# Graph kernel on one Trainium2 core: setup reordered with keys first, checks between rounds, batches of eight one-hots, 32-column target sums and constants in PSUM

## The diff under test

The diff does the following. Names of lines are those of the kernel before where they exist there.

1. **Keys first.** The six passes that make the keys in natural order now stand directly behind the table copies; the integer tables, `dense_idx` and `key` follow. The checks, the signs and the digits are split into eleven pieces, of which one runs on DVE after each of the rounds 1 to 11. The zeroing of `junk` is gone.
2. **A third row buffer.** The second and fourth load go to a second place in `u_sb` and `x_sb`. The second load is issued right behind the first; the wait for `digits_made` moves to the first load that goes to the arena (load 5).
3. **One-hots.** `HB` is 8. No batch is made in chunk 0; the 196 batches are spread over the other 253 rounds.
4. **Target sums in 32 columns.** The target's one-hot has 32 columns instead of 128. A one-hot of five columns (`SPAN`) for the position within the window stands beside the 98 of the source and is scaled by the same activation, which now has 103 columns; it takes the place of `block_w`. The second product of PE has weights of 32 columns, 5 columns to multiply with, and goes to one of four groups of 32 partitions in turn. At the end DVE copies 392 columns out and PE turns them with four small products.
5. **Constants in PSUM.** `iota_f`, `earlier` and `prior` are copied to PSUM bank 7 before the rounds, and the one-hots and the comparisons with the mask read them there.

The diff, cut to its core:

```diff
-HB = 4
+HB = 8
+QUART = 32
+SPAN = P // QUART + 1
...
-    hot_hi = carve(2, HB, NB)
-    hot_hw = carve(2, HB, NB)
-    hot_dst = carve(2, HB, P)
+    hot_hi = carve(2, HB, NB + SPAN)
+    hot_hw = carve(2, HB, NB + SPAN)
+    hot_dst = carve(2, HB, QUART)
...
-    row_at = [(u_sb, 0), (x_sb, 0)], [(arena, 0), (arena, STREAMS * ROW)]
+    row_at = [(u_sb, 0, ROW), (x_sb, 0, ROW)], [(arena, 0, ROW), (arena, STREAMS * ROW, ROW)], [(u_sb, STREAMS * ROW, FIRST_ROW), (x_sb, STREAMS * ROW, FIRST_ROW)]
...
+    row_in = [rows_at[2 if n % 2 and c == 0 else n % 2] for n, (c, i, m) in enumerate(LOADS)]
...
     def hots_upto(rnd):
-        return (rnd + 1) * HOT_BATCHES // ROUNDS
+        return max(0, rnd + 1 - CHUNKS[0][0]) * HOT_BATCHES // (ROUNDS - CHUNKS[0][0])
...
         load_rows(0)
-        act.wait_ge(digits_made, 1)
         load_rows(1)
...
                 act.wait_ge(rows_done, rnd + 1)
+                if load + 2 == FIRST_ARENA:
+                    act.wait_ge(digits_made, 1)
                 load_rows(load + 2)
...
+        copy_turned(0, dst_f)
+        copy_turned(1, src_f)
+        copy_turned(2, w_tab[:, :])
+        r = slice(0, QB - 1)
+        link(v.tensor_scalar(key_nf[:, r], dst_nf[:, r], float(GROUP), None, ALU.is_ge))
...
+        dve.sem_inc(key_made, 1)
...
-        link(v.tensor_tensor(block_w[:, :, 1], dst_f, w_tab[:, :], ALU.mult))
-        link(v.tensor_tensor(block_w[:, :, 0], w_tab[:, :], block_w[:, :, 1], ALU.subtract))
...
+        iota_ps = banks[:, 7, 0:P]
+        prior_ps = banks[:, 7, P:3 * P]
+        earlier_ps = banks[:, 7, 2 * P:3 * P]
+        v.tensor_copy(iota_ps, iota_f[:, :])
+        link(v.tensor_copy(prior_ps, prior[:, :]))
...
-                return v.tensor_tensor(to, iota_f[:, 0:size].unsqueeze(1).broadcast_to([P, HB, size]), digit[:, at].unsqueeze(2).broadcast_to([P, HB, size]), ALU.is_equal)
-            is_digit(hot_hi[:, n % 2], src_hi, NB)
+                return v.tensor_tensor(to, iota_ps[:, 0:size].unsqueeze(1).broadcast_to([P, HB, size]), digit[:, at].unsqueeze(2).broadcast_to([P, HB, size]), ALU.is_equal)
+            is_digit(hot_hi[:, n % 2, :, 0:NB], src_hi, NB)
+            is_digit(hot_hi[:, n % 2, :, NB:NB + SPAN], dst_step, SPAN)
             is_digit(hot_lo[:, n % 2], src_lo, P)
-            is_digit(hot_dst[:, n % 2], dst_lo, P).then_inc(hots_made, 1)
+            is_digit(hot_dst[:, n % 2], dst_lo, QUART).then_inc(hots_made, 1)
...
-                    last = v.scalar_tensor_tensor(junk[:, s, 0:2 * P], keys[:, s, e], key[:, t:t + 1], prior[:, :], ALU.is_equal, ALU.mult, accum_out=same_before[:, t - SUM_TILES:t - SUM_TILES + 1])
+                    last = v.scalar_tensor_tensor(junk[:, s, 0:2 * P], keys[:, s, e], key[:, t:t + 1], prior_ps, ALU.is_equal, ALU.mult, accum_out=same_before[:, t - SUM_TILES:t - SUM_TILES + 1])
...
+            if rnd == 1:
+                signs()
+            if rnd == 2:
+                count_outside()
...
+            if rnd == 10:
+                dst_steps()
+            if rnd == 11:
+                read_bad()
...
-                b0 = BASE[col // 2] // P
+                s0 = BASE[col // 2] // QUART
...
-                last = mm(banks[:, 5, b0:b0 + 2], hot_dst[:, n % 2, t, :], block_w[:, col, :], start=False, stop=end, skip_group_check=True)
+                at = t % 4 * QUART
+                last = mm(banks[at:at + QUART, 5, s0:s0 + SPAN], hot_dst[:, n % 2, t, :], hot_hw[:, n % 2, t, NB:NB + SPAN],
+                          start=False, stop=end, tile_position=(0, at), skip_group_check=True)
...
+        pe.wait_ge(quarters_set, 1)
+        pe.wait_ge(deg_copied, 1)
+        for r in range(4):
+            last = mm(banks[r * QUART:(r + 1) * QUART, 6, P:P + NB], quarters, deg_sums.rearrange("p (b r) -> p r b", r=4)[:, r, :],
+                      start=True, stop=True, tile_position=(0, r * QUART), skip_group_check=True)
```

More of the change, by code:

```diff
@@ L1065, in fast @@
     FULL = (QB - 1) * P
-    assert TILES * P >= E and 0 < REST < GE and QF >= FULL
+    assert 4 * QUART == P and HB % 4 == 0 and TILES * P >= E and 0 < REST < GE and QF >= FULL
     RUNS = window_starts(E, N, NT - P)
@@ L1452, in fast @@
     LOADS = [(c, i, min(LOAD_ROUNDS[near], n - i)) for c, (n, near) in enumerate(CHUNKS) for i in range(0, n, LOAD_ROUNDS[near])]
+    row_in = [rows_at[2 if n % 2 and c == 0 else n % 2] for n, (c, i, m) in enumerate(LOADS)]
+    assert CHUNKS[0][1] == 0 and all(near for n, near in CHUNKS[1:])
+    FIRST_ARENA = min(n for n, z in enumerate(row_in) if z is rows_at[1])
     LOADED = [0] * len(LOADS)
@@ L1909, in setup_dve @@
             size, near = CHUNKS[c]
-            keys, weights = row_in[load % 2]
+            keys, weights = row_in[load]
             if not near:
```

160 lines of the change are left out of this document (95 added, 65 removed).

## What the kernel has to compute

```python
def _L0_gnn_ref(feat, edge_weight, src, dst):
    s = jnp.concatenate([src, loop]); d = jnp.concatenate([dst, loop])
    w = jnp.concatenate([edge_weight, jnp.ones((n,), feat.dtype)])
    deg_out = jax.ops.segment_sum(w, s, num_segments=n)
    deg_in = jax.ops.segment_sum(w, d, num_segments=n)
    wn = w * inv_sqrt_out[s] * inv_sqrt_in[d]
    # ten times:
    agg = jax.ops.segment_sum(h[s] * wn[:, None], d, num_segments=n)
    h = (1.0 - ALPHA) * agg + ALPHA * feat_0
x = _layernorm(x + _L0_gnn_ref(x, edge_weight, src, dst), axis=-1)
x = _layernorm(x + _L1_gnn_ref(x, edge_attr_64, edge_index, ...), axis=-1)   # attention over the edges
```

## Baseline

| | us |
|---|---|
| median of 3 runs | 10065.58 (10062.63 to 10071.41) |
| span of the profiled execution, first to last instruction | 10063.8 |
| setup until the first gather of the run (L1634) | 1734.1 |
| POOL busy over the span | 7343.7 (73%) |
| PE busy over the span | 8794.6 (87%) |
| DVE busy over the span | 5147.9 (51%) |
| ACT busy over the span | 5554.1 (55%) |

### Profiler output for the unedited kernel

The page is one execution under the profiler, slowest core; times in us unless marked ns, Lnnn a source line. Parts: engine busy times, 40 slices in busy tenths (PEclk is TensorE's granted clock), DMA queues, the critical chain, the costliest instruction groups (busy, mean ns, idle before and its releaser), DMA issues.

```text
span 10063.8 us, 145017 instructions
## 1 busy us (share of the span) xinstructions
PE 8794.6 (87%) x50360; PEld 5055.3 (50%) x50360; DVE 5147.9 (51%) x14830; ACT 5554.1 (55%) x7215; POOL 7343.7 (73%) x7701
## 2 busy tenths in 40 slices
PE   5899992999999999999999999999999866666665
PEld 5899991333333333333333333333333565556665
DVE  8788881444444444444444443444434455566666
ACT  1233331777777777777777787777877511111111
POOL 5677777777777777777777777777777377777776
PEclk5555555999999999999999999999999767767677
DMA  8982322999999999999999999999989565555554
GB/s 298 388 331 72 77 70 66 345 347 311 347 312 345 348 310 349 310 346 348 309 346 311 347 346 309 348 308 348 344 310 342 181 163 144 144 144 144 143 143 119
DMA packets 1378009, 2669.57 MB, mean 265 GB/s; under 512 B 683776, under 2 KB 713379, under 8 KB 1377270
## 3 DMA queue, kind: packets, MB, share of 16 engines
q1 hardware_dynamic: 958006, 2245.72, 62.7%
q0 software_dynamic: 248000, 261.74, 10.9%
q10 hardware_dynamic: 171264, 152.74, 5.3%
HBM read 2426.96 MB, written 232.42 MB: 264 GB/s over the span
## 4 chain that ended last, share of the span: by engine, by line
PE 42%; POOL 36%; issue 13%; DVE 5%; DMA 3%; ACT 1%; SPq 0%; DVEq 0%; POOLq 0%; ACTq 0%
PE banks L2299 29%; POOL arena L1634 19%; POOL arena L1648 15%; PE banks L2268 5%; PE banks L2350 3%; DVE arena L1897 2%; PE banks L2269 2%; POOL dense L1610 2%; DVE arena L1930 1%; PE banks L2343 1%; DMA arena<-node_rows,src_idx 1%; DMA x_sb<-in_edge_weight_dram 1%; PE banks L2377 1%; ACT arena L1682 1%; DMA u_sb<-key_rows 0%
## 5 line engine op out<-in xcount | busy, mean ns | idle before, releaser
L1634 POOL DMA_INDIRECT arena<-node_rows,src_idx x4800 | 4582.1, 955 | 1581.5 <-issue 1453.7
L1703 ACT ACTIVATE arena<-arena 128x1024 f32<-128x1024 f32 x4900 | 4761.8, 1044 | 1506.4 <-DMA arena<-dense 1349.3
L2299 PE MATMUL banks<-arena,u_sb 128*64 128x512 f32 x11760 | 2610.8, 595 | 209.7 <-ACT arena L1703 209.4
L2299 PE MATMUL banks<-arena 128*64 128x512 f32 x12240 | 2714.4, 595 | 19.6 <-ACT arena L1703 19.4
L1648 POOL DMA_INDIRECT arena<-kv_rows,src_idx x1568 | 1502.2, 958 | 597.1 <-issue 477.7
L2299 PEld LDWEIGHTS banks<-arena,u_sb 128*64 128x64 f32 x11760 | 843.4, 138 | 1678.5 <-issue 1588.1
L2042 DVE TENSOR_SCALAR arena<-banks,rel,w_tab 128x128 f32<-128x128 f32 x4800 | 1604.3, 404 | 123.5 <-DVE arena L2059 97.7
L2299 PEld LDWEIGHTS banks<-arena 128*64 128x64 f32 x12240 | 880.9, 137 | 1539.7 <-issue 1459.6
L1610 POOL DMA_INDIRECT dense<-arena x1012 | 1077.2, 1064 | 359.4 <-issue 305.9
L2268 PE MATMUL banks<-arena 128*128 128x98 f32 x3136 | 1141.4, 468 | 140.8 <-ACT arena L1682 140.8
L1682 ACT ACTIVATE arena<-arena,w_tab 128x98 f32<-128x98 f32 x1568 | 461.5, 365 | 977.7 <-DVE arena L1897 970.0
(11 more groups left out here) (243 smaller groups left out, 6116.2 us busy)
## 6 DMA issues: line engine op xcount, KB each, us to landing
arena<-dense SPq DMA_DIRECT2D x3550, 512.0 KB
dense<-blank SPq DMA_DIRECT2D x5, 26112.0 KB, 190.0
arena<-in_dst_dram SPq DMA_DIRECT2D x195, 512.0 KB
arena<-node_rows,src_idx POOLq DMA_INDIRECT x4800
arena<-in_edge_attr_dram SPq DMA_DIRECT2D x195, 256.0 KB, 3.3
u_sb<-key_rows ACTq DMA_DIRECT2D x26, 1792.0 KB
dense<-blank SPq DMA_DIRECT2D x1, 44800.0 KB, 202.8
arena<-key_rows ACTq DMA_DIRECT2D x23, 1792.0 KB, 9.1
```

The costliest lines, as they stand in the source:

```text
L1634: gp.indirect_dma_start(out=rows_in[:, n % ROWS, s, :], out_offset=None, in_=node_rows[k % 2], in_offset=bass.IndirectOffsetOnAxis(ap=src_ ...
L1703: nc.scalar.activation(planes[:, q % PLANES, half, :], ring[:, n % SLOTS, :], ACT.Relu, scale=-1.0 if half else 1.0).then_inc(planes_act, 1)
L2299: done = mm(banks[h * D:(h + 1) * D, sum_slot(k, g), :], u, rows[:, h * 512:(h + 1) * 512], start=first, stop=last, tile_position=(0, h * ...
```

## Timing with the edit

New time over old: 0.991, so faster.

The changed kernel takes **9975.36 us** (median of 4 runs, 9971.94 to 9978.82), the kernel before 10064.69 in the same session (4 runs, 10062.63 to 10071.41): a ratio of **0.991, 95% interval 0.9898 to 0.9922**. It is faster by 89 us where 126 were forecast, and lies inside the range of 9900 to 10000. The execution whose profile follows has a span of 9975.0 us.

A forecast was written before the change was run, and what follows sets the result against it. POOL's queue was taken to bound the setup from 418 us, DMA landings from 90 to 418, DVE's passes before. Gains of 38 (start) and 88 (PSUM constants), 126 us, gave 9940 us; range 9900 to 10000.

The forecast's parts named there:

- Start: Start of the rounds: keys made first bring the first scatter-add from 89.8 to 52.0 us, a gain of 38 us.
- Clears, chunks 0 and 1: Clears and the first two chunks, paced by DMA landings: lengths taken as unchanged, gain 0, at most 54.4 us.
- Passes moved among the scatter-adds: DVE passes moved into rounds 1 to 11: 21 us in all, hidden by landing waits, counted as nothing.
- Constants in PSUM: POOL's 813 folded writes: 1.274 us apiece instead of 1.386, 91 us less 3 kept back, gain 88 us.
- PE's rate: PE in the folded chunks: 5.6 us a round if 32-column weights are no cheaper, else about 3.7.
- So PE's gain is worth nothing by itself, and its cover is POOL's queue: PE's products in the folded chunks: PE ends at 1570 even at 5.6 us a round, hidden behind POOL's queue.
- about 35 us for the last load and the spilled edges: End of the setup: term added to PE's end, 165 + 1568 x t, if POOL follows PE.
- PE becomes the bound: Rival: switching partition groups stalls PE and POOL follows; decides above 0.896 us a tile; 10100 us at 1.0; chance 0.02.
- half freed port: Rival on POOL's folded writes: about half of the shortening by PSUM constants comes; 9984 us; chance 0.08.
- a start that is swallowed: Rival in chunks 0 and 1: longer landings lose the start's 38 us, 88 stay; 9978 us; chance 0.06.
- The port not freed: Rival on POOL's folded writes: they stay at 1070 ns, only the start counts; 10028 us; chance 0.08.
- no gain at all: Rival for the whole kernel: the bound isn't shortened, for another reason; within 20 us of before; chance 0.02.

The follow-up runs named there:

- The three kernels without the wait: Changed kernel with: products grouped by width, 9946.3 us; one-hots begun at round 11, not 19, 9948.1; spilled-edge fetch two rounds before the end, not eight, 9948.87.
- the grouped kernel: Changed kernel with each batch's eight target products issued behind its eight full-width ones: 9946.3 us, ratio 0.988.

## Afterwards

### Why the prediction was right or wrong

- **Start: right.** Forecast: load issued at 34.6, clear at 44.3, first scatter-add at 52.0. Measured 35.0, 44.8 and 52.8. Gain 37.0 for 38.
- **Clears, chunks 0 and 1: right, with a small error.** Taken as unchanged; they were 5.6 us shorter together (205.7 to 203.0, 119.7 to 116.8). This is no gain that can be told from none: in the kernel before with grouped products, which leaves both chunks as they were, they take 200.3 and 118.7. The large clear landed after 195.0 us instead of 202.8.
- **Passes moved among the scatter-adds: right in the sum, wrong in two readings.** The passes take 30 us of DVE, not 21 (and fifteen at 0.95 with six at 1.8 are 25): a reduction of one input takes 1.79 us, not 0.95. The other reading is that POOL is held by DVE instructions with two inputs in SBUF. Passes with one input hold it too, in the changed kernel's timeline:

```profile
103.37 0.98 DVE L1904 TENSOR_SCALAR arena<-arena 128x1568 int32<-128x1568 int32 x1
103.64 2.81 POOL L1618 DMA_INDIRECT dense<-arena  x1 [0.30 <-issue]
104.39 0.98 DVE L1905 CAST arena<-arena 128x1568 f32<-128x1568 int32 x1
```

  An undisturbed scatter-add takes 1.55 us. So the rule of the port that was weighed against the move is at work. Yet chunk 0 did not become up to 21 us longer: the time that its scatter-adds take above 1.55 us is much the same as before (POOL is busy for 126.7 us in its window, and was for 125.7), since the one-hots, which held them before, left these rounds. Its cover, the landing wait, is still there (51.4 us).
- **Constants in PSUM: right, the size slightly high.** Writes 969 ns for 968 forecast. The gain over the folded rounds to the fetch is 82 us for 88, and 5.7 of it is the hold that moved, so 76; the fixed idle before a write came out at 0.32 us (296.1 / 916) where 0.305 was taken. The 5.6 us of chunks 0 and 1 and the 5.7 of the hold made that up, so that the whole, 37.0 + 5.6 + 82.0, is 124.6 for 126: so close by luck. In the kernel before, the constants alone gave 86 us of the whole time. That the same write takes 1.10 us when `iota` is in SBUF shows the cause of these writes' length as forecast: DVE instructions with two inputs in SBUF. The Trainium skill, "SBUF — State Buffer", section "SBUF: two separate sides", says that such an instruction holds the port pair against a GpSimd operation that reads SBUF; the runs agree, and put 131 ns on a write's mean.
- **PE's rate: the upper bound came true.** 0.88 us a tile in the folded chunks, forecast at no more than 0.896; its first product at 161.5 (about 165), its last at 1568.4 (1570). From the one to the other, slower stretches of chunks 0 and 1 included, that is 0.897 us a tile.
- **"So PE's gain is worth nothing by itself, and its cover is POOL's queue": wrong, and this is the failed step.** In the kernel before, the list was there at 1545.2 and POOL came for it at 1680.6, 135.4 us later. POOL got there 124.6 us sooner, and the list came 37.3 us later, at 1582.5: 161.9 against 135.4 of cover leaves 26.5, the wait of 26.9 less the usual 0.3. The size behind it was "about 35 us for the last load and the spilled edges" between PE's end and POOL's last write. No rows stand beside it; it equals the difference of the forecast's own two ends, 1605 and 1570. Measured: 14.1 us from PE's last product to the first fetch (copy, turned products, spill one-hots, 32 small products that take 6.99 us together), and 57.2 us on POOL: 14.2 for six fetches, of which 6.5 are the hold by DVE's multiplication, 43 for 32 writes, the two spilled ones and their issue. That is 71 us. With 71 in the formula of the rival "PE becomes the bound", 165 + 1568 x t + 71 reaches 1605 at t = 0.873 us, not 0.896. The formula's t runs from PE's first product to its last, 0.897 as measured, and 161.5 + 1568 x 0.897 + 71 is 1639, the measured end of POOL's last write; with 35 in its place it would be 1603. So this rival had come true, and not slower than before, but 35 us slower than the forecast. Two of the prediction's own signs say the same: PE was to be idle at times and done well before POOL, and was busy for 1192.5 of 1195 us; and POOL was to wait for nothing of DVE's, and did once. 9940 and 35 are the measured 9975. The time still lies in the range by luck: its upper end, 10000, was set for a half freed port and a start that is swallowed, and the rival that happened had been given 10100 and a chance of 0.02. The three kernels without the wait, 9946.3, 9948.1 and 9948.9, lie within 9 us of the forecast, and the grouped kernel's last write ends at 1607.0, where 1605 was forecast.
- **Why PE got no cheaper.** The prediction had two values, 0.896 and about 0.6 if the narrow product costs a quarter, and took the higher to be safe, without a reason for it. The reason is the change of width. The Trainium skill, "TensorEngine Tiling (Array Packing)", section "Tiling Modes", states that a change of the tiling mode, though not of the tile, drains TensorE. The runs agree on both halves: 0.88 us whether the group turns or not, 0.50 with the widths grouped; the drain's price, some 0.2 us each way, is theirs.
- **The other rivals.** The port not freed (writes of 969 ns), the start swallowed by chunks 0 and 1, and no gain at all didn't happen.

### What to carry to other kernels

Work that is hidden behind a queue must be followed to the point in that queue where something needs its result: here POOL had 186 us of queue left when PE stopped in the kernel before, but 51 us of it stood behind the first DMA that needed PE's sums, and could cover nothing. When a part of a queue gets faster, look again at every wait in it that had slack before. Where matmuls of two weight widths alternate, group them; and where DVE compares against a constant beside POOL-issued DMAs, put the constant into PSUM (86 us here for two small copies).

### What was not expected of the hardware

- A change between weights of 128 and of 32 columns cost PE some 0.2 us each time, as much as the narrow pair seemed to take; turning through the partition groups, and alternating two accumulations at equal width (0.86 us a tile both ways), cost nothing.
- One DVE instruction of 1218 ns for the one-hots of eight tiles went with longer writes on POOL than shorter ones for four tiles each: 1103 ns against 1070 a write, with both inputs in SBUF. A write is held by the rest of the one instruction that it meets, so long ones cost more.
- An indirect DMA that meets the DVE multiplication of 6.68 us is done 0.83 to 0.84 us behind its end, whether it starts 0.04 us behind the multiplication's start (7.47 us long) or 0.84 us (6.68 us long). Held writes beside one-hots end 0.84 us behind the end of a DVE instruction too, in 154 of 155 cases of the changed kernel with its constants in SBUF.
- The large clear takes 192.6 us with the five others held back and 190 to 195 with them queued behind it; holding them back didn't bring it in sooner.
- With the DMA engines at 0.37 of their time, 22 scatter-adds waited 0.6 us for landings; beside the clear, 6.1 us in the same window.
